# Casting mixed tiles in pairs on VectorE, and making every low part on GpSimd

**Trace summary.** How to read it: one execution, slowest core, us unless ns; L and a number is a source line. 1 busy time by engine, 2 the same in 40 slices (tenths; PEclk the granted TensorE clock), 3 DMA queues, 4 the chain that set the end, 5 groups by cost and what they waited for, 6 DMA issues and landing times.

```text
span 328.3 us, 6560 instructions; the slowest of 8 cores (326.2 to 328.3 us)
## 1 busy us (share of the span) xinstructions
PE 275.4 (84%) x2388; PEld 252.8 (77%) x2388; DVE 275.8 (84%) x616; ACT 209.2 (64%) x422; POOL 191.5 (58%) x227
## 2 busy tenths in 40 slices
PE   1697524478999799999999999999999999999970
PEld 0687424368998798898788799789999998699970
DVE  2486989799798999998999999899999873578882
ACT  2052610776686788788588888758787768936440
POOL 6076001877646778756566784665654544268892
PEclk9999755559899999999999999999999999999995
DMA  4823000000000000000000000000000000000002
GB/s 137 221 83 65 17 1 0 2 2 0 0 2 0 2 1 2 2 1 2 0 3 2 0 2 0 3 1 3 2 0 2 0 2 2 2 2 0 2 15 46
DMA packets 6075, 5.17 MB, mean 16 GB/s; under 512 B 4404, under 2 KB 5660, under 8 KB 6044
## 3 DMA queue, kind: packets, MB, share of 16 engines
q1 hardware_dynamic: 5501, 4.17, 5.0%
q10 hardware_dynamic: 543, 0.59, 0.7%
HBM read 3.24 MB, written 0.51 MB: 11 GB/s over the span
## 4 chain that ended last, share of the span: by engine, by line
PE 36%; DVE 33%; issue 12%; ACT 8%; DVEq 0%
PE ps L805 17%; DVE fx L1391 8%; PE ps L730 6%; DVE Fh L1400 5%; DVE nmax L1489 4%; PE ps L820 4%; PE ps L835 2%; ACT ps L965 2%; ACT prob L1011 2%; DVE fkh L1417 1%; PE ps L727 1%; PE ps L758 1%; DVE fg L1434 1%; DVE Fl L1407 1%; ACT probT L1020 1%
## 5 line engine op out<-in xcount | busy, mean ns | idle before, releaser
L1180 POOL TENSOR_TENSOR Fl<-fx,Fh 128x496 fp32r<-128x496 f32 x80 | 100.1, 1252 | 64.2 <-DVE Fh L1400 64.0
L805 PE MATMUL ps<-fkh,Fh 128*124 128x248 f32 x384 | 73.0, 300 | 8.1 <-ACT Fh L1097 4.6
L965 ACT ACTIVATE ps<-fq,mix 128x496 f32<-128x496 f32 x96 | 64.3, 681 | 16.4 <-DVE fx L1391 16.2
L1391 DVE SCALAR_TENSOR_TENSOR fx<-fg,mix,ps 128x496 f32<-128x496 f32 x96 | 69.0, 720 | 5.0 <-ACT ps L965 4.8
L805 PE MATMUL ps<-fkh,Fl 128*124 128x248 f32 x384 | 66.6, 283 | 0.5 <-POOL Fl L1180 0.4
L805 PE MATMUL ps<-fkl,Fh 128*124 128x248 f32 x384 | 66.5, 283 | 0.0
L1400 DVE CAST Fh<-fx 128x496 fp32r<-128x496 f32 x93 | 63.6, 684 | 0.0
L805 PEld LDWEIGHTS ps<-fkh,Fh 128*124 128x124 f32 x384 | 55.4, 191 | 10.6 <-issue 4.8
L1011 ACT ACTIVATE prob<-ps,nmax 124x248 f32<-124x248 f32 x128 | 52.4, 462 | 13.6 <-DVE nmax L1489 13.4
L805 PEld LDWEIGHTS ps<-fkh,Fl 128*124 128x124 f32 x384 | 54.4, 189 | 1.1 <-POOL Fl L1180 0.6
L805 PEld LDWEIGHTS ps<-fkl,Fh 128*124 128x124 f32 x384 | 54.8, 191 | 0.0
(11 more groups left out here) (231 smaller groups left out, 479.9 us busy)
## 6 DMA issues: line engine op xcount, KB each, us to landing
halved<-in_halved SPq DMA_DIRECT2D x1, 936.0 KB, 12.6
xt<-in_x SPq DMA_DIRECT2D x3, 250.0 KB
late<-in_late SPq DMA_DIRECT2D x1, 644.0 KB, 13.5
zs<-zh SPq DMA_DIRECT2D x8, 62.0 KB, 2.0
zs<-zl SPq DMA_DIRECT2D x8, 62.0 KB, 2.3
out_dram<-h_all SPq DMA_DIRECT2D x4, 124.0 KB
weights<-in_weights SPq DMA_DIRECT2D x1, 256.0 KB, 13.6
xt<-in_x ACTq DMA_DIRECT2D x1, 250.0 KB
```

What stands on the lines that cost most here:

```text
L805: mm = pe.matmul(dst, F_[:, u % 2, o, ft, b * N + t * NT:b * N + (t + 1) * NT], k_[:, par, ft, b * N:(b + 1) * N], start=n == 0, stop=n == ...
L965: nc.scalar.activation(part(n), fq[:, (par + shift) % 2, ft, :], ACT.Copy, scale=mix[:, 0, ft, head:head + 1]).then_inc(part_ready, 1)
L1180: gp.tensor_tensor(Fl[:, u % 2, o, ft, :], fx[:, k % 4], Fh[:, u % 2, o, ft, :].bitcast(F32), ALU.subtract).then_inc(lo_ready[True], 1)
L1391: nv.scalar_tensor_tensor(out=fx[:, k % 4], in0=fg[:, (par + shift) % 2, ft, :], scalar=mix[:, 1, ft, head:head + 1], in1=part(n), op0=ALU ...
```

**Timings so far.**

| what | value |
|---|---|
| time, median of 3 runs | 330.47 us |
| profiled execution; span of its slowest core | 330.05 us; 328.3 us |
| busy in the span: TensorE, VectorE, ScalarE, GpSimd | 275.4, 275.8, 209.2, 191.5 us |
| shares of the chain that ended last: TensorE, VectorE, issue, ScalarE | 36, 33, 12, 8% |
| casts of mixed tiles on VectorE (L1400), whole span | 93, busy 63.6 us, shortest 400 ns, mean 684 ns, longest 1460 ns |
| the same from 70 to 230 us | 71, busy 49.6 us |
| low parts on VectorE (L1407), whole span; 70 to 230 us | 16, median 667 ns; 12, busy 8.1 us |
| low parts on GpSimd (L1180), whole span; 70 to 230 us | 80, busy 100.1 us, mean 1252 ns; 59, busy 73.9 us |

**Computes.**

```python
dots = jnp.einsum('bhnd,bhmd->bhnm', q, k)
attn_grass = jnp.einsum('bhnd,bhmd->bhnm', qgr, kgr) ** 2 * grassman_scale   # qgr, kgr: QR factors
attn_eucl = dots * scale
attn_riem = dots ** 2 * riem_scale
a = jnp.concatenate([attn_eucl, attn_riem, attn_grass], axis=1)              # 24 maps
a = (a - bn_mean) * inv + bn_beta
a = jnp.einsum('oc,bcnm->bonm', conv_w, a) + conv_b[None, :, None, None]     # 8 heads out of 24 maps
a = jax.nn.softmax(a, axis=-1)
out = jnp.einsum('bhnm,bhmd->bhnd', a, v)
```

**Patch.** VectorE no longer casts a tile after each mixing step; after every second one it casts two tiles, which lie side by side in `fx` and in `Fh`, with one instruction of 128 x 992. All six low parts of a unit are made by GpSimd, and the two semaphores for low parts become one. The prologue keeps single casts.

```diff
@@ -518,15 +518,9 @@
             return n, 0 <= n < ALL_TILES, shift, unit, k // FT, k % FT
 
 
-        ON_POOL = (0, 1, 3, 4, 5)
-
-        def is_on_pool(k):
-            return k % TILES in ON_POOL
-
-        def lows(p, k, on_pool):
-
-            share = len(ON_POOL) if on_pool else TILES - len(ON_POOL)
-            return share * (UNITS * p + k // TILES) + sum(is_on_pool(j) == on_pool for j in range(k % TILES + 1))
+        def lows(p, k):
+
+            return TILES * UNITS * p + k + 1
 
         def pairs(prologue, slot, epilogue):
 
@@ -604,7 +598,7 @@
             mb_ready, qs_ready, kh_ready, kl_ready = (
                 sem("mb_ready"), sem("qs_ready"), sem("kh_ready"), sem("kl_ready"))
             part_ready, mixed_ready, hi_ready = sem("part_ready"), sem("mixed_ready"), sem("hi_ready")
-            lo_ready = {True: sem("lo_on_pool"), False: sem("lo_on_dve")}
+            lo_ready = sem("lo_ready")
             l_ready, nmax_ready, unit_row = sem("l_ready"), sem("nmax_ready"), sem("unit_row")
             exp_done, t_ready, pt_ready = sem("exp_done"), sem("t_ready"), sem("pt_ready")
             o_ready, oT_ready, rden_ready = sem("o_ready"), sem("oT_ready"), sem("rden_ready")
@@ -800,8 +794,7 @@
                         for n, (F_, k_, ft) in enumerate(terms):
                             if s % 4 == 0 and n == 2 * FT:
 
-                                for on_pool, lo in lo_ready.items():
-                                    pe.wait_ge(lo, lows(p, TILES * u + FT * (o + 1) - 1, on_pool))
+                                pe.wait_ge(lo_ready, lows(p, TILES * u + FT * (o + 1) - 1))
                             mm = pe.matmul(dst, F_[:, u % 2, o, ft, b * N + t * NT:b * N + (t + 1) * NT],
                                            k_[:, par, ft, b * N:(b + 1) * N], start=n == 0, stop=n == len(terms) - 1)
                         return mm
@@ -1175,10 +1168,10 @@
                     def low(p, k, par):
 
                         n, exists, shift, u, o, ft = tile_of(p, k)
-                        if exists and is_on_pool(k):
+                        if exists:
                             pool.wait_ge(hi_ready, n + 1)
                             gp.tensor_tensor(Fl[:, u % 2, o, ft, :], fx[:, k % 4], Fh[:, u % 2, o, ft, :].bitcast(F32),
-                                             ALU.subtract).then_inc(lo_ready[True], 1)
+                                             ALU.subtract).then_inc(lo_ready, 1)
 
                     def expand(q, third):
 
@@ -1206,7 +1199,7 @@
                             if k == T_Q3:
                                 pool.wait_ge(mb_ready, q)
                             else:
-                                pool.wait_ge(lo_ready[True], lows(q - 1, tile_stepped(T_K3) - 1, True))
+                                pool.wait_ge(lo_ready, lows(q - 1, tile_stepped(T_K3) - 1))
                                 pool.wait_ge(kl_ready, FT * q + 2)
                             pool.wait_ge(side_free, count + 1)
                             fill_unit(2 * q + (1 if k == T_Q3 else 2), fq[:, par, 1, :] if k == T_Q3 else kx[:, 2, :])
@@ -1386,7 +1379,7 @@
                             dve.wait_ge(part_ready, n + 1)
                             if n >= 4:
 
-                                dve.wait_ge(lo_ready[is_on_pool(k - 4)], lows(p, k - 4, is_on_pool(k - 4)))
+                                dve.wait_ge(lo_ready, lows(p, k - 4))
                             head = UH * u + o
                             nv.scalar_tensor_tensor(out=fx[:, k % 4], in0=fg[:, (par + shift) % 2, ft, :],
                                                     scalar=mix[:, 1, ft, head:head + 1], in1=part(n),
@@ -1399,18 +1392,19 @@
                             dve.wait_ge(mixed_ready, n + 1)
                             nv.tensor_copy(Fh[:, u % 2, o, ft, :], fx[:, k % 4]).then_inc(hi_ready, 1)
 
-                    def low(p, k, par):
+                    def high_two(p, k, par):
 
                         n, exists, shift, u, o, ft = tile_of(p, k)
-                        if exists and not is_on_pool(k):
-                            dve.wait_ge(hi_ready, n + 1)
-                            nv.tensor_tensor(Fl[:, u % 2, o, ft, :], fx[:, k % 4], Fh[:, u % 2, o, ft, :].bitcast(F32),
-                                             ALU.subtract).then_inc(lo_ready[False], 1)
+                        if exists:
+                            dve.wait_ge(mixed_ready, n + 2)
+                            j = FT * o + ft
+                            nv.tensor_copy(Fh[:, u % 2].rearrange("p o f n -> p (o f) n")[:, j:j + 2],
+                                           fx[:, k % 4:k % 4 + 2]).then_inc(hi_ready, 2)
 
                     def step(p, k, par):
                         mixed(p, k, par)
-                        low(p, k - 2, par)
-                        high(p, k - 1, par)
+                        if k % 2:
+                            high_two(p, k - 1, par)
 
                     def split_k(q, par, n, ft):
 
@@ -1695,7 +1689,6 @@
                         for n in range(FT + 1):
                             mixed(0, n, 0)
 
-                        low(0, 2, 0)
                         for n in range(FT + 1, TILES + 1):
                             mixed(0, n, 0)
                             high(0, n - 1, 0)
```

**After the run.** Change in run time: +0.53%.

The kernel takes 332.99 us after the change (median of 10 runs) and 330.72 us before it (10 runs): a ratio of 1.0053 with a 95% interval of 1.0030 to 1.0075. It is slower by half a per cent. The profiled execution took 333.57 us; its cores have spans from 326.3 to 331.8 us, where before they lay between 326.2 and 328.3 us. So in these two executions the fastest core lost nothing, and the slowest, which is the metric, lost 3.5 us.

The account below looks back on a forecast made before the run. TensorE and VectorE were taken as nearly full from about 70 to 285 us, with VectorE ceasing to limit. 330.5 us less 3.4 us of TensorE waits, prologue about nothing, gave 327.1 us, range 324.2 to 330.4.

Parts of the forecast that it names:

- The casts: VectorE, 70 to 230 us: some 36 paired casts, 25 us plus 10 us waiting, replace 71 costing 49.6 us; 14 us less.
- The low parts: 12 low parts move from VectorE to GpSimd: VectorE loses 8.1 us, GpSimd gains 12 x 1.25 = 15 us.
- so collisions should get fewer: A pair's two GpSimd subtractions, 2.5 us, mostly end before VectorE's next pair cast, a slot of about 3.3 us later.
- GpSimd's room: GpSimd, busy 41.75 us of 65, was said to have room for the 15 us it gains.
- The credit for TensorE's waits: About half of TensorE's 6.9 us of listed waits from 70 to 230 us is gained: 3.4 us.
- The way to slower that I named: Late GpSimd low parts stall VectorE's mixing; 0.2 us added wait in each of 10 units gives 332.5 us; slower overall 0.12.

**Why the prediction was wrong.**

I forecast 327.1 us, faster by about 1%, with a range of 324.2 to 330.4 us. It measured 332.99 us, slower by 0.5%.

**Main cause.** The change made one other instruction of VectorE wait for GpSimd: the subtraction `qs` = `qa` - `qs`, done once while each next pair is prepared, so at three places, went from 1.1 to 1.6 us to 3.7 to 3.9 us at each of them. When it was replaced by an operation of the same shape that reads one operand from PSUM and is not held, the changed kernel took 321.32 us; the same replacement in the kernel before gave 328.33 us. So without the hold the change gains 7.0 us (2.1%), and with it it loses 2.3 us by the medians.

**How it reaches the end.** Late `qs`, late row maximum, late mixing, late product, and TensorE waits ahead of the value features of the next pair, for which VectorE's product must first give a PSUM bank free: 1.2 to 2.2, 0.2 and 0.3 us at the three places before the change, 2.5 to 3.9, 1.6 and 1.8 us after. Behind these waits the granted clock fell below full on 7, 1 and 5 of the 8 cores, where before it had fallen on 1, 0 and 0. Cores with two falls ended at 328.1 to 331.8 us, those with one at 326.3 to 327.4 us, and the slowest core is the metric. On that core, 331.8 us against 319.1 us for the median core of the changed kernel without the hold, two falls make some 6.4 us of the 12.7 us: 3.0 us between the first place and the second, by a core of the same execution that kept its clock there, and 3.4 us behind the third, by three such cores. The other 6.3 us are lost on the way to the three places: 3.5, 0.9 and 2.0 us. That the waits bring on the falls is argued from this: with the waits at the second and third place down to 0 there was no fall behind them on any core.

**The casts: right.** A paired cast was estimated at 0.7 us; its shortest is 677 ns, against 2 x 400 ns for two single ones. For 70 to 230 us I put the paired casts at 35 us with waiting; they took 33.5 us (35 casts), down from 49.6 us. VectorE's busy time there fell by 10.1 us only (151.3 to 141.2 us), where I had put 22 us: the held subtractions put 7.6 us back, and since an instruction can start before the one ahead of it has ended, durations add up to more than busy time.

**The low parts: right in size.** 8.1 us left VectorE, and GpSimd's low parts grew from 73.9 to 88.5 us in that stretch, 14.6 us where 15 were forecast.

**The step that failed: "so collisions should get fewer".** I had argued that the two low parts which GpSimd makes of a pair mostly end before VectorE's next paired cast. That counts collisions of the casts only, and there the loss did shrink: the mean excess over the shortest cast fell from 0.28 us on 93 casts to 0.24 us on 45. I did not look for VectorE's other instructions that GpSimd can hold, and so put their cost at nothing, though the trace before had the `qs` subtraction at 1.11 us beside a median of 0.67 us for VectorE's low parts, subtractions of the same row length. (With the expansions moved away from it, the `qs` subtraction took 0.67 us.) And I judged GpSimd's room by its busy share, 41.75 us of 65, which says nothing on whether one place is full. Both halves of the change lengthen the hold: with the paired casts alone the subtraction took 2.0 to 2.7 us and the kernel 332.15 us, with the low parts alone 2.3 to 2.8 us and 330.03 us.

**The credit for TensorE's waits: wrong in sign, and too small in principle.** I took half of the 6.9 us of waits that are listed for TensorE from 70 to 230 us as the gain. The list rose to 9.1 us with the hold. Without the hold it fell to 4.0 us, and yet the kernel gained 7.0 us against its control, so the listed waits did not bound what an earlier VectorE is worth. On the median core the gain was 0.5 us up to the first place, 0.8 us from there to the second, 2.5 us to the third and 1.9 us behind it, and the control's slowest core lost a further 1.5 us to a fall of its clock; what makes TensorE faster by more than the listed waits was not tested.

**The way to slower that I named was another one.** As the strongest way to a slower kernel, priced at 332.5 us, I feared late low parts from GpSimd that stall the mixing. TensorE waited only 0.6 us for low parts from 70 to 230 us, and VectorE's mixing is not listed as waiting for GpSimd on the slowest core. That this price lies near the measured time is chance.

**What to carry to other kernels.**

When work is moved to GpSimd, list every instruction of VectorE that can be held by it, and look at the places where GpSimd's instructions follow each other without a break, not only at its busy share. The length of such a run is no measure of the hold: eight expansions in a row held the same subtraction until it had taken 1.1 us in the kernel before and 2.0 to 2.7 us with the paired casts alone. A held instruction shows as a long duration, not as a wait, and in the chain as "issue"; compare the longest with the shortest of the same form. If TensorE waits behind it, look at the granted clock of every core, since one wait may cost twice: here a wait of 1.8 us was followed, on five of eight cores, by a fall that cost a further 1.6 to 3.4 us.

**What the runs showed of the hardware.**

A VectorE instruction held by GpSimd is not let in when the GpSimd instruction in flight ends. On core 3 of the changed kernel the subtraction `qs` = `qa` - `qs`, 64 x 496 with both operands in SBUF, started at 75.59 us and saw six further GpSimd instructions start (75.61 to 78.31 us) before it got in, at about the time the seventh started (78.67 us, 1.69 us long instead of 1.25 us). In the kernel before, with eight expansions of a matrix in a row on GpSimd, the second start after it was the lengthened one (0.85 instead of 0.40 us). With the paired casts alone, on core 3, the same eight expansions kept it out to their end at all three places: the instruction behind them, a low part, was the lengthened one (1.68 to 1.69 us). What opens the gap was not found.

The Trainium skill, page "SBUF — State Buffer", section "Who interferes with whom", says that a VectorE instruction with two SBUF inputs contends with a GpSimd instruction that reads SBUF, and one with at most one SBUF input, outside the two-port modes, does not. The traces agree: the subtraction with two SBUF operands took up to 3.92 us, and the operation of the same shape with one operand from PSUM 0.74 us at every place, beside the same run of GpSimd. The same page of the Trainium skill says in its section "Summary: rules for kernel authors" that the second one to issue is blocked until the first finishes; here the hold went over several GpSimd instructions, and the measurement decides.

A wait of equal length need not have an equal effect on TensorE's clock: at the third place all eight cores of the changed kernel waited 1.78 to 1.84 us, and in the 4 us after it the granted clock was lowered on five of them (a mean of 0.52 to 0.57, where 0.50 is the 1.2 GHz level) and stayed at 1.00, the 2.4 GHz level, on three. Nor does the longer wait have the more falls: after waits of 1.6 us at the second place it fell on one core, and with the paired casts alone after waits of 1.2 us at the third place on five.
